# First attention layer in eleven passes, with the projections issued ahead of the numerators and seven unread products a pass

## The chip, the core and the metric

One NeuronCore of a Trainium2 chip runs the whole program. The metric is device time in microseconds (us) of one execution; lower is better. TensorE (PE in the profile; PEld is its weight load) multiplies matrices, VectorE (DVE) does elementwise work and reductions, ScalarE (ACT) does functions and copies, GpSimd (POOL) issues the indirect DMAs, SyncE (SP) issues the other DMAs. Each engine works through its own list of instructions in order and waits on semaphores that others raise. TensorE's clock is granted at one of two levels, 1.2 GHz (0.50 in the profile) or 2.4 GHz (1.00).

## The reference, cut to what matters

Four layers run on 8 sequences of 1024 tokens with 128 features, each with a layer norm ahead and a residual behind. The change lies in the first, a linear attention with 16 heads of 8 features, and in the routing of the second, a mixture of 8 experts of which each token uses two:

```python
q, k, v = proj(Wq, bq), proj(Wk, bk), proj(Wv, bv)
q_kern, k_kern = exp(q - max(q)), exp(k - max(k))          # max over the 8 features of a head
kv = einsum('bhsd,bhse->bhde', k_kern, v)                  # over the sequence
denom = einsum('bhqd,bhd->bhq', q_kern, k_kern.sum(2)) + 1e-06
y = einsum('bhqd,bhde->bhqe', q_kern, kv) / denom
x = x + y @ Wo.T + bo
...
gate = softmax(layernorm(x) @ Wg.T);  topk_val, topk_idx = top_k(gate, 2)
```

The third layer is an attention with squared causal scores, the fourth another mixture of experts. Neither is touched.

## The kernel before, in words

All of x stays in SBUF (`X`). A sequence is 8 tiles of 128 tokens. The first attention runs one body per sequence boundary (`each_pair`): in `body(i, back, front)` the back half finishes sequence i and the front half begins sequence f = i + 1. Each engine has its own `body` with its own order, and the semaphores (`a0_...`) tie them together. The bodies for i = 1 to 6 are a hardware loop; the first two and the last stand outside.

TensorE's order in a body (L1338 to L1387): numerators of sequence i (`qT` by `kvm`, the masked key-value product), transposes of the quotients `y`, output projection (a bias product with 3 rows and the weight product for each tile, helper `biased`, L1265 and L1266), transposes of `xn2` (the second layer norm's rows), transposes of `xn` (the next sequence's first layer norm), gate products (L1365), then for the next sequence 8 projections of 384 columns, with the routing's prefix sums (`routing_sums`, L1273 to L1280) behind the sixth, and last, per half sequence, the key-value products (L1384) and the transposes of the exponentiated queries. Transposes all go through L1260.

VectorE's order (L834 to L920): denominators, reciprocal, quotients (L843 to L849), statistics of the next sequence's rows (L857, L860), addition of the attention's output to `X` (L865) and its statistics (L871, L874), an inverse square root in 11 small dependent steps (`rsqrt`), the normalised rows `xn2` (L885) and `xn` (L891), then `routing`: some 25 small instructions that depend on one another (L322 to L384), between which calls of `beside(k)` put the row maximum (L904) and its subtraction (L906) for one projection tile after the other. Ahead of writing `xn2` it waits until all 16 scatters of the sequence before have landed (`a0_scat`); the same wait stands ahead of `idx`. The body ends with `kvm` (L918, L919), which the next body's numerators need.

ScalarE copies transposed blocks out of PSUM (L673), copies the values (L689), takes the exponential of a half sequence's queries and keys (L692) and that of the gate logits (L684). GpSimd scatters a sequence's rows to the experts' regions in HBM with 16 indirect DMAs (L597) once `idx` is there. When all scatters of all 8 sequences have landed, the loads of expert rows (`XT`) begin, and with them the second layer.

PSUM has 8 banks of 512 float columns. Before, numerators are in banks 5, 6, 2, 3, projections in 2 and 3, outputs in 2 and 3, transposes in 0, 1 and 5, 6, key-values in 4, gates and routing sums in 7.

Of the kernel before, what the change touches and what calls it, by code (L numbers as in the profile page):

```python
# [7 lines left out]
P = 128  # L8
D = 128
SEQS, SEQ = 8, 1024  # L10
TOKENS = SEQS * SEQ
T = SEQ // P
H, DH = 16, 8
E = 8
# [37 lines left out]
def program(nc, x_in, consts, bias_row, w_attn0, w_attn1, w_gate, w_out0, w_exp0, w_exp1, b_out0, b_out1,  # L52
# [10 lines left out]
    with ExitStack() as ctx:  # L63
# [104 lines left out]
        for name in ("const_in w_in bias_in bias_split bias_rows setup_done zeroed "  # L168
# [24 lines left out]

        def rsqrt(v, work):

            r, a, t = work[:, 0], work[:, 1], work[:, 2]
            v.tensor_scalar(r.bitcast(i32), a.bitcast(i32), 1, None, ALU.logical_shift_right)
            v.drain()
            v.tensor_scalar(r.bitcast(i32), r.bitcast(i32), -1.0, float(0x5F3759DF), ALU.mult, ALU.add)
            for _ in range(3):  # L200
                v.drain()
                v.scalar_tensor_tensor(t, r, -0.5, r, ALU.mult, ALU.mult)
                v.drain()
                v.tensor_tensor(t, t, a, ALU.mult)
                v.drain()
                v.scalar_tensor_tensor(r, t, 1.5, r, ALU.add, ALU.mult)
            v.drain()
# [37 lines left out]

        def each_sequence(eng, run):
            run(0)
            with eng.Fori(1, SEQS) as i:
                run(i)
# [47 lines left out]
        def scattered(n):  # L297

            return [(s("a0_scat"), 32 * T)] if n == 0 else [(s(f"a1_scat{t}"), 32) for t in tiles]

        def each_pair(eng, body):


            body(-1, False, True)
            body(0, True, True)
            with eng.Fori(1, SEQS - 1) as i:
                body(i, True, True)
            body(SEQS - 1, True, False)
# [7 lines left out]
        def routing(v, i, gates, beside):  # L316

# [16 lines left out]
            v.tensor_copy(xn2[:, 0:T, D + 1], lr[:, 3, :])  # L334
# [34 lines left out]
            v.tensor_tensor(pos, banks[7][:, 256:256 + T * E].rearrange("p (t e) -> p t e", e=E),  # L369
                            carry[0][:, :].unsqueeze(1).broadcast_to([P, T, E]), ALU.add)  # L370
            v.drain()
            v.tensor_tensor(carry[0][:, :], carry[0][:, :], banks[7][:, 320:320 + E], ALU.add)
# [8 lines left out]
            for signal, count in scattered(0):  # L381
                wait_earlier(v, signal, count * i)
            v.tensor_copy(idx[:, 0:T, 0], lr[:, 4, :])
            v.tensor_copy(idx[:, 0:T, 1], lr[:, 5, :]).then_inc(idx_ready, 1)  # L384
# [199 lines left out]
        def _(g):  # L584
# [8 lines left out]
            def scatter(n, i, ready):  # L593
                wait_apart(g, ready, i + 1)
                for t in tiles:
                    for c in range(2):
                        g.indirect_dma_start(xs[n], bass.IndirectOffsetOnAxis(idx[:, t, c:c + 1], 0),  # L597
                                             xn2[:, t, 0:XW], None).then_inc(s(f"a{n}_scat"), 16)
# [16 lines left out]
            def sequence(i):  # L615
                scatter(0, i, s("a0_idx"))
            each_sequence(g, sequence)
# [26 lines left out]
        def _(a):  # L644
# [24 lines left out]
            def evac_pair(src, dst, wait, i, done, per=2):  # L669

                for half in range(2):
                    a.wait_ge(wait, per * i + half + 1)
                    a.activation(dst[:, 512 * half:512 * (half + 1)], banks[src + half][:, :], ACT.Copy)\  # L673
                        .then_inc(done, 1)

            def body(i, back, front):
                if back:
                    evac_pair(0, qT, s("a0_t3"), i, s("a0_yT"))
                    evac_pair(0, qT, s("a0_t4"), i, s("a0_x2T"))
# [913 lines left out]
```

## Time and profile before

| | us |
|---|---|
| three runs, median | 1781.63 |
| lowest and highest | 1774.25, 1799.1 |
| profiled execution, its own time | 1770.11 |
| span of that execution, first to last instruction | 1768.3 |
| mean granted clock of TensorE | 0.876 |

Busy over the span: PE 1430.8 us (81%), PEld 1094.7 (62%), DVE 1031.9 (58%), ACT 736.7 (42%), POOL 711.5 (40%). A busy share over the whole span says little here, since the first attention takes only the stretch up to about 428 us; in the page's 40 slices of 44 us each, the granted clock of the first ten reads 9, 5, 5, 6, 5, 6, 5, 5, 6, 5 tenths, and 7 to 9 in all that follow. The three runs differ by 1.4% from lowest to highest.

### The profile page before, as it was taken

Reading aid. Unit: us, or ns where it says so; the run is one execution under the profiler, and the core shown is the slowest. Engines: PE = TensorE matmul, PEld = TensorE weight load, DVE = VectorE, ACT = ScalarE, POOL = GpSimd, SP = SyncE. Lnnn points to the kernel's source line nnn. Section 1 sums busy time; section 2 is a strip of 40 time slices with the busy share of each in tenths; the row PEclk is TensorE's granted clock in tenths of the full one; section 3 lists DMA queues with packets and bytes.
Section 4 is the critical chain, followed back from the end, with each engine's and each line's share of the span. In section 5 each row is a group of like instructions: output and inputs, shape, how many; then the busy total and the mean of one; then the engine's idle time right before and its main releaser. Section 6 shows DMA issues by size and latency. Waiting matters only on the chain.

```text
span 1768.3 us, 41337 instructions
## 1 busy us (share of the span) xinstructions
PE 1430.8 (81%) x13840; PEld 1094.7 (62%) x13840; DVE 1031.9 (58%) x3827; ACT 736.7 (42%) x2207; POOL 711.5 (40%) x768
## 2 busy tenths in 40 slices
PE   5777777772998884688788878788876799999998
PEld 2444445542877773455555555555565799999997
DVE  4556555552554444888888888888744222222258
ACT  1112111110222222667666666676643344444443
POOL 1033333333665553112344444444447055555510
PEclk9556565565999997799999999999987899999999
DMA  4000000003555552010111111111005577777766
GB/s 128 2 24 24 24 24 24 24 24 91 165 163 147 147 144 66 5 25 22 26 39 38 34 40 35 37 39 35 25 23 162 170 217 226 227 228 225 225 194 178
DMA packets 151514, 163.46 MB, mean 92 GB/s; under 512 B 20019, under 2 KB 122299, under 8 KB 151378
## 3 DMA queue, kind: packets, MB, share of 16 engines
q1 hardware_dynamic: 133970, 127.79, 26.1%
q0 software_dynamic: 17408, 33.87, 5.5%
q8 instruction: 84, 1.38, 0.3%
q14 instruction: 52, 0.43, 0.1%
HBM read 116.96 MB, written 46.70 MB: 93 GB/s over the span
## 4 chain that ended last, share of the span: by engine, by line
PE 40%; issue 23%; POOL 16%; ACT 8%; DVE 6%; POOLq 4%; DVEq 2%; DMA 1%; SPq 0%
PE bank L1266 11%; POOL ys L609 8%; ACT score L727 7%; POOL xs L597 4%; PE bank L1421 4%; PE bank L1401 4%; PE bank L1451 3%; PE bank L1415 3%; POOLq L214 3%; PE bank L1265 3%; POOL xs L633 2%; PE bank L1260 2%; PE bank L1314 2%; PE bank L1303 2%; PE bank L1365 1%
## 5 line engine op out<-in xcount | busy, mean ns | idle before, releaser
L1303 PE MATMUL bank<-XC,WT 128*128 128x256 f32 x1408 | 342.6, 387 | 20.1 <-DVE XC L964 20.1
L609 POOL DMA_INDIRECT ys<-YT,spot x288 | 285.0, 990 | 92.9 <-issue 92.9
L1303 PEld LDWEIGHTS bank<-XC,WT 128*128 128x128 f32 x1408 | 258.1, 193 | 55.3 <-DVE XC L964 26.6
L625 POOL TENSOR_SCALAR_AFFINE_SELECT score<-score 128x2048 f32<-128x2048 f32 x64 | 140.0, 2187 | 367.6 <-ACT score L727 367.6
L664 ACT ACTIVATE HT<-bank,WT 128x256 f32<-128x256 f32 x416 | 174.4, 470 | 232.2 <-PE bank L1303 229.6
L932 DVE TENSOR_TENSOR YT<-bank,BT 128x256 f32<-128x256 f32 x176 | 74.5, 424 | 321.5 <-DMA ys<-YT,spot 192.1
L1314 PEld LDWEIGHTS bank<-WT,HT 128*128 128x128 f32 x1664 | 202.6, 192 | 5.5
L1314 PE MATMUL bank<-WT,HT 128*128 128x128 f32 x1664 | 202.9, 275 | 0.0
L217 POOL TENSOR_TENSOR word<-word 1x1 f32<-1x1 f32 x152 | 27.9, 183 | 429.0 <-DVE idx L384 254.0
L1266 PE MATMUL bank<-WA,xnT 128*128 128x384 f32 x256 | 167.7, 748 | 0.1
L662 ACT ACTIVATE SG<-bank,WT 128x256 f32<-128x256 f32 x144 | 60.4, 471 | 218.4 <-PE bank L1303 218.4
L633 POOL DMA_INDIRECT xs<-xn,idx x128 | 127.8, 998 | 47.8 <-issue 30.9
L597 POOL DMA_INDIRECT xs<-xn,idx x128 | 124.8, 975 | 37.9 <-issue 37.9
L727 ACT ACTIVATE score<-bank 128x512 f32<-128x512 f32 x256 | 132.2, 603 | 17.6 <-PE bank L1401 17.6
L1291 PE MATMUL bank<-K,XT 128*128 128x128 f32 x352 | 71.6, 286 | 59.0 <-DMA XT<-xs 58.3
L1467 PE MATMUL bank<-K,xn 128*128 128x128 f32 x64 | 20.2, 316 | 115.0 <-ACT score L727 97.8
L1265 PEld LDWEIGHTS bank<-brow,ones 3*128 3x128 bf16 x256 | 24.0, 94 | 126.0 <-issue 68.0
L1260 PE MATMUL bank<-K,xn 128*128 128x128 f32 x128 | 33.1, 429 | 80.6 <-DVE xn L885 60.7
L673 ACT ACTIVATE qT<-bank 128x512 f32<-128x512 f32 x48 | 28.6, 597 | 163.4 <-PE bank L1260 163.2
L964 DVE COPY XC<-bank 128x256 f32<-128x256 f32 x176 | 73.4, 418 | 36.9 <-PE bank L1291 35.3
L956 DVE SCALAR_TENSOR_TENSOR HT<-bank,WT,SG 128x256 f32<-128x256 f32 x144 | 62.9, 479 | 54.7 <-ACT SG L662 54.6
L1265 PE MATMUL bank<-brow,ones 3*128 3x384 bf16 (+2 forms) x256 | 81.7, 319 | 15.2 <-ACT xnT L698 11.1
(222 smaller groups left out, 2772.2 us busy)
## 6 DMA issues: line engine op xcount, KB each, us to landing
WT<-w_exp SPq DMA_DIRECT2D x88, 514.5 KB, 3.8
XT<-xs SPq DMA_DIRECT2D x144, 130.0 KB, 2.8
WT<-w_exp SPq DMA_DIRECT2D x72, 258.5 KB, 2.7
got<-ys SPq DMA_DIRECT2D x64, 128.0 KB, 2.8
BT<-b_out SPq DMA_DIRECT2D x89, 64.0 KB, 4.1
ys<-YT,spot POOLq DMA_INDIRECT x288
X<-x_in SPq DMA_DIRECT2D x8, 512.0 KB, 4.1
xs<-xn,idx POOLq DMA_INDIRECT x256, 2.3
```

The lines of the kernel that those rows point to most:

```text
L597: g.indirect_dma_start(xs[n], bass.IndirectOffsetOnAxis(idx[:, t, c:c + 1], 0), xn2[:, t, 0:XW], None).then_inc(s(f"a{n}_scat"), 16)
L609: g.indirect_dma_start(ys[n], bass.IndirectOffsetOnAxis(spot[m][:, a_:a_ + 1], 0), YT[u][:, a_, :], None, bounds_check=2 * TOKENS - 1, oob ...
L625: g.affine_select(out=all_scores, in_=all_scores, compare_op=ALU.is_ge, fill=0.0, base=0, pattern=[[0, H], [1, P]], channel_multiplier=-1)\
L633: g.indirect_dma_start(xs[1], bass.IndirectOffsetOnAxis(idx[:, slot(i, t), c:c + 1], 0), xn2[:, slot(i, t), 0:XW], None).then_inc(s(f"a1_s ...
L664: last_ = a.activation(HT[u][:, cc, :], hp[:, c, :], ACT.Gelu_apprx_tanh, bias=bias)
L727: last = a.activation(score[:, t % 2, g, :, :].rearrange("p h c -> p (h c)"), banks[g][:, :], ACT.Square, scale=1.0 / DH)
L932: v.tensor_tensor(YT[u][:, :, :], banks[6 + u][:, 0:ROWS].rearrange("p (a d) -> p a d", d=D), bt[:, :].unsqueeze(1).broadcast_to([P, ROWS ...
L964: v.tensor_copy(XC[u], banks[u][:, 0:ROWS]).then_inc(s(f"b{n}_cols{u}"), 1)
L1265: pe.matmul(dst, ones3[:, :], brow[:, col:col + n], start=True, stop=False)
L1266: return pe.matmul(dst, lhsT, rhs, start=False, stop=True)
L1303: last = pe.matmul(hp[:, c, :], WT[m][:, P * cc:P * (cc + 1)], XC[u], start=True, stop=True)
L1314: last = pe.matmul(banks[6 + u][:, D * a_:D * (a_ + 1)], HT[u][:, c, P * a_:P * (a_ + 1)], rhs, start=(c == 0), stop=(c == chunks - 1))
```

## The change

The bodies become eleven passes, written out one after the other on all engines without a loop. In pass i (from -2 to 8) four sequences are in hand: i + 2 is normalised (`norm`), i + 1 is projected (`project`), i is attended (`attend`), i - 1 is routed (`route`). `xn2` and `idx` alternate between two halves (`turn`), with a semaphore each for the scatters (`a0_scat0`, `a0_scat1`), so that a sequence waits for the scatters of the one two before it.

TensorE issues transposes of `xn`, two projections, the numerators, transposes of `xn2` of the sequence before, and then the other projections among the transposes of `y`, output projections, gates and key-values. The output's bias is one product of 512 columns for four tiles in place of four. `warm` multiplies the identity with 512 constant columns into a bank whose content nobody reads: twice ahead of the first transposes, once ahead of the numerators, twice ahead of each half of the key-values, seven a pass. PSUM banks are given out anew: projections in 0 and 1, transposes in 2 and 3, numerators in 4 to 7, outputs in 4 and 5, gates and sums in 6, key-values in 7.

VectorE begins a pass with `kvm`, then the maxima and subtractions of two tiles, the quotients, and the routing chain with everything else laid beside it: the other maxima, the addition of attention, the statistics, the first steps of the inverse square root. It ends with the last steps of that root, `xn` and `xn2`. The separate wait instructions on GpSimd and VectorE (`wait_apart`) are plain semaphore waits in this stage.

The diff's core:

```diff
+        def passes(body):
+            for i in range(-2, SEQS + 1):
+                body(i, i + 2 < SEQS, 0 <= i + 1 < SEQS, 0 <= i < SEQS, 0 <= i - 1 < SEQS)
...
+            def scatter(i):
+                g.wait_ge(s("a0_idx"), i + 1)
+                for t in range(T * (i % 2), T * (i % 2) + T):
+                    for c in range(2):
+                        g.indirect_dma_start(xs[0], bass.IndirectOffsetOnAxis(idx[:, t, c:c + 1], 0),
+                                             xn2[:, t, 0:XW], None).then_inc(s(f"a0_scat{i % 2}"), 16)
...
+                maxima = {0: 4, 1: 5, 3: 6, 4: 7, 6: 8, 7: 9, 9: 10, 10: 11, 11: 12, 12: 13, 13: 14, 14: 15}
+                attention = {5: lambda: add_attention(0), 6: lambda: stats2(0), 8: lambda: add_attention(1),
+                             9: lambda: stats2(1), 10: lambda: moments_of(T)}
+                if attend:
+                    v.wait_ge(s("a0_kv"), i + 1)
+                    v.tensor_tensor(kvm[:, 0:D], banks[7][:, 288:288 + D], block, ALU.mult)
+                    v.tensor_scalar(kvm[:, D:D + H], ...).then_inc(s("a0_kvm"), 1)
+                early()        # maxima 0 to 3, then denominators, reciprocals, quotients
+                v.drain()
+                if route:
+                    routing(v, i - 1, banks[6][:, 288:288 + T * E].rearrange("p (t e) -> p t e", e=E), beside)
...
+                if attend:
+                    turn = T * (i % 2)
+                    if i >= 2:
+                        v.wait_ge(s(f"a0_scat{i % 2}"), 32 * T * (i // 2))
...
+                def output(half):
+                    pe.wait_ge(s("a0_yT"), 2 * i + half + 1)
+                    pe.matmul(banks[4 + half][:, :].rearrange("p (t d) -> p t d", d=D), ones3[:, :],
+                              brow[:, R_O0:R_O0 + D].unsqueeze(1).broadcast_to([3, 4, D]),
+                              start=True, stop=False, skip_group_check=True)
...
+                def keys_values(half):
+                    warm(2 + half, 2)
+                    pe.wait_ge(s("a0_exp"), 2 * f + half + 1)
+                    pe.wait_ge(s("a0_v"), T * f + 4 * half + 4)
...
+                def warm(bank, times):
+                    for _ in range(times):
+                        pe.matmul(banks[bank][:, :], ident, K[:, C_SHIFT:C_SHIFT + 4 * P], start=True, stop=True)
+                def flip_rows(half):
+                    if f > 0:
+                        pe.wait_ge(s("a0_qT"), 2 * i + half + 1)
+                    if half == 0:
+                        warm(2, 2)
+                    pe.wait_ge(s("a0_ln1"), 2 * f + half + 1)
+                    transposes(lambda t: xn[:, t, :], half, s("a0_t1"))
+                def numerators():
+                    warm(4, 1)
+                    pe.wait_ge(s("a0_kvm"), i + 1)
+                    pe.wait_ge(s("a0_qT"), 2 * i + 2)
...
+                def gates():
+                    pe.wait_ge(s("a0_y"), (T // 2) * i + 3)
...
+                flip_rows(0)
+                flip_rows(1)
+                project_tile(0)
+                project_tile(1)
+                numerators()
+                flip_x2()
+                project_tile(2)
+                gates()
+                flip_y(0)
+                project_tile(3)
+                flip_y(1)
+                output(0)
+                project_tile(4)
+                output(1)
+                keys_values(0)
+                project_tile(5)
+                if route:
+                    routing_sums(banks[6], 352, s("a0_mask"), i - 1, s("a0_pre"))
+                project_tile(6)
+                project_tile(7)
+                keys_values(1)
```

ScalarE's order follows TensorE's: `xn` copies, values 0 and 1, `xn2` copies, first `y` copy, gate exponential, value 2, second `y` copy, value 3, first exponential, value 4, first query copy, values 5 to 7, second exponential, second query copy.

## Rows read from the trace of the kernel before

**Rows 1.** Windows: microseconds, busy time and count by engine, PEclk, DMA share, GB/s.
```profile
42.20:372.60 330.40, 262.42 (x1059) 158.72 (x1058) 189.50 (x840) 63.76 (x133) 97.24 (x106) 0.61 0.06 20
```

**Rows 2.** Instructions on tile kvm: min/median/max ns, first and last start.
```profile
L918 DVE TENSOR_TENSOR kvm<-bank,K x8: 291/292/292, 42.2 to 372.6; 128x128 f32<-128x128 f32 x8
```

**Rows 3.** Chain that ended last, 201 to 247 us: start, length, what.
```profile
201.08 4.20 PE bank L1260 x16
205.28 3.21 PE bank L1365 x16
...
225.15 0.98 POOL xs L597
...
244.22 2.31 DMA xs<-xn,idx
```

**Rows 4.** Windows again, short stretches, for the granted clock (third number from the end).
```profile
208.40:224.40 16.00, 16.00 (x48) 5.76 (x48) 9.54 (x39) 2.87 (x8) 0.00 (x0) 0.50 0.00 0
226.87:240.50 13.63, 10.24 (x65) 7.58 (x63) 8.70 (x37) 2.91 (x5) 10.28 (x12) 1.00 0.15 49
155.20:158.60 3.40, 3.06 (x12) 2.15 (x12) 3.36 (x14) 1.20 (x2) 0.00 (x0) 0.50 0.00 0
158.61:162.00 3.39, 3.39 (x24) 2.65 (x24) 0.45 (x2) 1.43 (x3) 0.00 (x0) 1.00 0.00 0
281.50:283.50 2.00, 2.00 (x8) 1.27 (x7) 1.93 (x15) 0.60 (x1) 1.39 (x3) 0.50 0.10 33
```

**Rows 5.** Windows, one whole body of before, kvm to kvm (DVE is the third engine).
```profile
228.72:275.68 46.96, 36.29 (x153) 22.21 (x152) 27.18 (x120) 9.14 (x19) 15.65 (x17) 0.64 0.07 23
```

**Rows 6.** Timeline, VectorE: start, length, instruction, count [idle before it].
```profile
230.60 0.19 DVE L843 TENSOR_SCALAR den<-bank 128x32 f32<-128x32 f32 x1 [0.30 <-PE bank L1346]
...
233.14 0.76 DVE L849 TENSOR_TENSOR y<-bank,den 128x256 f32<-128x256 f32 x2
...
199.08 0.18 DVE L204 TENSOR_TENSOR rs<-rs 128x16 f32<-128x16 f32 x1
199.33 0.17 DVE L206 SCALAR_TENSOR_TENSOR rs<-rs 128x16 f32<-128x16 f32 x1
...
199.92 2.14 DVE L885 TENSOR_SCALAR xn<-X,mv,rs 128x128 f32 x8
```

**Rows 7.** Timeline, TensorE at granted clock 1.00.
```profile
39.72 0.60 PE L1260 MATMUL bank<-K,qk 128*128 128x128 f32 x4
...
227.53 1.15 PE L1384 MATMUL bank<-val,qk 128*128 128x129 f32 x8
...
229.32 2.22 PE L1346 MATMUL bank<-kvm,qT 128*128 128x144 f32 x16 [0.20 <-DVE kvm L919]
...
48.08 0.49 PE L1266 MATMUL bank<-WA,qT 128*128 128x128 f32 x2
...
855.98 0.33 PE L1265 MATMUL bank<-brow,ones 3*128 3x384 bf16 x1
856.24 0.91 PE L1266 MATMUL bank<-WA,xnT 128*128 128x384 f32 x2
```

**Rows 8.** Groups by line and form, 29 to 425 us: busy us, mean ns.
```profile
L904 DVE TENSOR_REDUCE mx<-bank 128x32 f32<-128x256 f32 x62 | 26.3, 425 | 46.1 <-PE bank L1266 46.1
L906 DVE TENSOR_TENSOR qk<-bank,mx 128x256 f32<-128x256 f32 x62 | 25.7, 414 | 1.5
L692 ACT ACTIVATE qk<-qk 128x1024 f32<-128x1024 f32 x16 | 16.8, 1048 | 0.0
L673 ACT ACTIVATE qT<-bank 128x512 f32<-128x512 f32 x48 | 28.6, 597 | 163.4 <-PE bank L1260 163.2
```

**Rows 9.** Timeline, the last sequence's routing chain and the first expert load.
```profile
398.06 0.22 DVE L327 TENSOR_REDUCE lr<-lg 128x8 f32<-128x64 f32 x1 [0.32 <-ACT lg L684]
...
404.15 0.17 DVE L383 CAST idx<-lr 128x8 int32<-128x8 f32 x1 [0.49 <-issue]
...
428.36 0.42 SPq L485 DMA_DIRECT2D XT<-xs  x1
```

More of the change, by code:

```diff
@@ L297, in scattered @@
         def scattered(n):
[L299 to L308, printed above, removed]
+            return [(s(f"a0_scat{u}"), 16 * T) for u in range(2)] if n == 0 else [(s(f"a1_scat{t}"), 32) for t in tiles]
+        def passes(body):
+            for i in range(-2, SEQS + 1):
+                body(i, i + 2 < SEQS, 0 <= i + 1 < SEQS, 0 <= i < SEQS, 0 <= i - 1 < SEQS)
         def spread(a):
@@ L380, in routing @@
             v.drain()
[L381 to L384, printed above, removed]
+            v.tensor_copy(idx[:, turn:turn + T, 0], lr[:, 4, :])
+            v.tensor_copy(idx[:, turn:turn + T, 1], lr[:, 5, :]).then_inc(idx_ready, 1)
             beside(14)
@@ L613, in send_all @@
                 every_group(g, n, send_group)
-            def sequence(i):
-                scatter(0, i, s("a0_idx"))
-            each_sequence(g, sequence)
+            for i in range(SEQS):
+                scatter(i)
             send_all(0)
@@ L696, in _ @@
+            passes(body)
             experts(0)
@@ L921, in body @@
-                v.drain()
-            each_pair(v, body)
+                v.drain()
+                for k in range(5, 12):
+                    if norm or attend:
+                        root(k)
+                        v.drain()
+                if norm:
+                    for t in tiles:
+                        last = v.tensor_scalar(xn[:, t, :], X[:, T * g2 + t, :], mv[:, t, 0:1],
+                                               rs[:, 0, t:t + 1], ALU.subtract, ALU.mult)
+                        if t % 4 == 3:
+                            last.then_inc(s("a0_ln1"), 1)
@@ L924, in experts @@
+                v.drain()
+            passes(body)
             def experts(n):
@@ L1254, in _, with transposes @@
         def _(pe):
-            def transposes(src, bank0, i, per, ready, done, halves=range(2)):
-                for half in halves:
-                    pe.wait_ge(ready, per * i + per * (half + 1) // 2)
-                    for t in range(4):
-                        last = pe.transpose(banks[bank0 + half][:, P * t:P * (t + 1)], src(4 * half + t), ident)
-                    last.then_inc(done, 1)
+            def transposes(src, half, done):
+                for t in range(4):
+                    last = pe.transpose(banks[2 + half][:, P * t:P * (t + 1)], src(4 * half + t), ident)
+                last.then_inc(done, 1)
             def biased(dst, lhsT, rhs, col, n):
@@ L1337, in _, with body @@
             pe.wait_ge(s("setup_done"), 1)
[L1338 removed]
+            def body(i, norm, project, attend, route):
                 f = i + 1
[L1340 to L1372 removed]
@@ new lines, in flip_x2 @@
+                def flip_x2():
+                    if not route:
+                        return
+                    turn = T * ((i - 1) % 2)
+                    for half in range(2):
+                        pe.wait_ge(s("a0_ln2"), 2 * (i - 1) + half + 1)
+                        if project:
+                            pe.wait_ge(s("a0_xT"), 2 * f + half + 1)
+                        elif attend:
+                            pe.wait_ge(s("a0_qT"), 2 * i + half + 1)
+                        transposes(lambda t: xn2[:, turn + t, 1:D + 1], half, s("a0_t4"))
@@ L1390, in _ @@
+                project_tile(6)
+                project_tile(7)
+                keys_values(1)
+            passes(body)
             experts(0)
```

334 lines of the change are left out of this document (175 added, 159 removed), and 4 rows, old and new, of the table S.

## The prediction

> **What bounds the kernel now.** I read the stretches first, then the chain of waits, then single bodies in order of time. From the first `kvm` to the last, 330 of the 1768 us pass at a mean granted clock of 0.61 [rows 1]; eight `kvm` lie 47.2 us apart ((372.6 - 42.2) / 7) [rows 2]. Nothing behind the first expert load is edited. So the prediction is one question: how long is a pass in place of 47.2, and what do its first and last passes add?
>
> The chain of a body [rows 3]: sixteen transposes 4.2, gates 3.2, eight projections of 2.0 each (16.00 for the eight, rows 4) with the routing laid between them, then sixteen scatters from 225.15, whose last landing (244.22 + 2.31) releases the next `xn2`. Two loops close here: projections at the low clock, and scatters that must land before the rows may be overwritten. VectorE is busy 27.2 of 47.0 us [rows 5], so no engine is full.
>
> The clock: TensorE was busy 16.00 of 16 us through eight projections, at 0.50 all the time. In every body it rose within the K/V products behind them, here at 226.87 (one row stands for the eight); once it also rose behind twelve transposes in 3.4 us. In three of eight bodies it had fallen again before the output products, behind gaps of about 1 us at the quotients (one row, 281.50, stands for the three) [rows 4].
>
> **The pass, step by step, at clock 1.00.** VectorE's list keeps its 120 instructions less three small waits: 27.2 us [rows 5]. About 40 drains cost 0.07 each where nothing is awaited (steps of 0.25 for instructions of 0.18, rows 6): 2.7. So 29.9, plus what it awaits.
>
> *Start.* Clock zero is the first half of `xn`. The last subtraction lies 3.0 us before it (seven root steps of 0.25, half of 2.14 [rows 6], a little more). From there ScalarE's value copy and exponential take 1.3 [rows 8] and the second K/V half with its transposes 1.15 + 0.5 [rows 7]: TensorE is free at about 0. Two products come first. Their price is in no row: a pair of 128 columns takes 0.49 and one of 384 takes 0.91 [rows 7], so 0.21 per 128 columns, 0.84 for a 512-column product in a row of others; bounds 0.8 and 1.21 (0.91 in proportion). I take 0.85, near the slope, since they follow one another, and 1.7 at 0.50. Then four transposes 0.6, ScalarE's copy 0.6 [rows 8] and hand-over 0.1, two projections 2.3 (0.33 + 0.91 less overlap each), one product 0.85, two numerator groups 1.3 (230.60 less 229.32) [rows 6, 7]: the second denominator at 7.4. VectorE has ended `xn2` at 3.3, `kvm` at 3.8 and the maxima and subtractions of two tiles (0.84 a tile [rows 8]) at 5.6 unless projections are late: it waits 1.8. Products on this path: 2.5 us.
>
> *Gates.* Quotients are done 3.3 later (230.60 to 233.90 [rows 6]), at 10.7. TensorE: numerators end 8.3, `xn2` transposes 9.5, a projection 10.6, gates 1.6 (half of 3.21 [rows 3]), 12.2: VectorE waits 1.6. The exponential stands on ScalarE behind the copy of transposed `y`: 0.6 + 0.6 + 0.3 against 0.95 of VectorE's work, so 0.5 more. What this queueing delays is the whole routing chain.
>
> *Behind.* Laid side by side, the other maxima, additions and statistics find their projection or output done, the sixth tile's with 0.6 to spare; the products before the first K/V half end as its exponential does. Before the second half TensorE stands idle for some 3 us.
>
> Sum: 29.9 + 1.8 + 1.6 + 0.5 = **33.8 us**, all at 1.00. Straight-line code in place of a loop: I take 0; bounds are a gain of 0.5 a pass (one register wait less) and a loss of 0.5 (the one idle "issue" of 0.49 in rows 9). GpSimd's scatter (20.0 us, 225.15 to 244.22 plus one) runs beside the pass and is waited for two passes later: nothing, unless a pass were under 21. No other DMA moves.
>
> **What the clock takes.** Two places lower it. The 3 us idle before the second K/V half: between the gaps of 1 us that let it fall in 3 of 8 and the long idle of every body that always did, I take 3 in 4; about 3.7 us of work then run at half speed on the start's path, 1.85 more. The gates (16 narrow products in 1.6 us, little else): like the quotient gaps, 3 in 8; then two transposes, two projections and both outputs at half speed (some 6 us more) make the sixth projection late by 5. So 33.8 + 1.4 + 1.9 = **37.1**. Bounds: 33.8 (never), 40.7 (both always).
>
> **The ends.** First `kvm` before: 42.2, eight projections at 0.50. Now the first K/V half has 3.4 us of products ahead with three projections behind it, and VectorE also norms the second sequence (statistics, root, 2.14 [rows 6]): 47, between 41 (at 1.00) and 48. The first attending pass has no routing, so 31 (37.1 less 2.1 of gate waits, 1.9, some 5 of the 6.3 us chain [rows 9], plus 2.9 for the sixth projection, now early on VectorE's list). Five full passes. The next has no normalisation, 4.4 less. From the eighth `kvm` to the seventh `idx`: 1.8 + 3.3 + 1.6 + 0.5, chain 5, additions and statistics 4.3, and a clock that is mostly low: 21, between 18 and 23. Then GpSimd is the bound: the eighth `idx` comes 16 us later, within the scatter before it, so two scatters follow one another, 0.5 + 2 x 20.3, and 3 to the first load.
>
> End of the stage = 47 + 31 + 5 x P + (P - 4.4) + 21 + 41.1 + 3 = 138.7 + 6 P. P = 37.1 gives 361.3 against 428.4 [rows 9]: **67 us less**. The profiled execution took 1770.1, 11.5 under the median shown, and would take 1703; against the median 1781.6 the prediction is **1714**. No difference at P = 48.3; 2% (35.6 us) at P = 42.3 and 54.2.
>
> The Trainium skill, "TensorE: Matmul & The Clock Gate", section "Why this matters for your kernels", advises to keep TensorE continuously busy to get past the low clock. By it every long busy stretch here would run at 1.00 and the time would be that of rival A. The trace disagrees: 16.00 us of busy projections stayed at 0.50 [rows 4].
>
> **Rivals.**
> *A. The clock holds.* No fall: P = 33.8, first `kvm` 41, 30, 18: 41 + 30 + 169 + 29.4 + 18 + 44.1 = 331.5, or **1685**. For: seven dense products where TensorE waits, and the rise in every body behind K/V products. Against: the 3 us idle. 0.14.
>
> *B. It falls at the gates and the two products before the first K/V half do not bring it back.* From the gates on TensorE then has, at 0.50: gates 3.2, transposes of `y` 2.1, five projections 10, outputs 6.8 (double of 8 x 0.42), products 6.8, K/V and transposes 3.3, sums 1: 33.2 against 21.6 available, 11.6 late. P = 45.4, the end at 411, **1764**, within 2%. For: projections did not raise the clock. Against: K/V products raised it in all eight bodies [rows 4], and the new products leave fewer gaps. 0.20.
>
> *C. The clock stays low, the products are a burden, and it ends slower.* TensorE's list at 0.50: eight projections 16, 32 transposes at 4.2 / 16 each 8.4, outputs 6.8, numerators and K/V 9.0, gates 3.2, sums 1, products 7 x 1.7 = 11.9: 56 a pass, TensorE the bound. Its place is the start: 3.4 us of products ahead of transposes that VectorE awaits. End: 48 + 51.6 + 5 x 56 + 51.6 + 23 + 44.1 = 498, or **1851**. It decides once P passes 48.3, that is, when most of the list runs at 0.50. For: the mean clock of 0.61 now. Against: the rise behind twelve transposes [rows 4]. 0.11.
> The same page, section "Part 4: PE-mode transpose", says that transposes do not count as busy and do not bring the full clock; by it the 32 transposes would leave the clock low, towards this rival. The trace disagrees: twelve of them alone stood ahead of the rise at 158.61 [rows 4].
>
> **The numbers.** Main case (P up to 42.3) 0.55, A 0.14, B 0.20, C 0.11. What a measurement here can tell from no change is about 2%, a little more than the runs' spread of 1.4%. The main case and A are faster: 0.69. B is within: 0.20. C is slower: 0.11. The range reaches from just under A (a start without waits for projections, 1 us a pass) to just above B, leaving out C and little else: 1678 to 1770. The main case's own bounds, P 34 to 42, are 1696 to 1744.
>
> **What would show it.** The middle `kvm`-to-`kvm` distances near 37 where now 47.2, the first near 31; mean clock from 42 us on between 0.75 and 0.9; the first expert load near 361; `xn2` no longer waiting for a landing; VectorE's idle time before `den` and before the first routing reduction, together about 4 us a pass; two scatters back to back at the end. Wrong if the clock stays near 0.6, if maxima wait for the sixth projection in every pass, or if VectorE's unwaited part is far from 30.

## The result, and the profile after

Four runs of the changed kernel gave 1660.58 to 1667.38 us, median **1664.68**; the kernel before, on the same chip, has a median of 1780.84 over four. The ratio is 0.933, with a 95% interval of 0.9259 to 0.9402: faster, by 116 us. The forecast was 1714, and its range ended at 1678; so the sign was right, and the size was outside the range, on the good side. In the runs further down, executions more than 1.5% above the fastest of the same kernel are called slow and enter no ratio; e3 and e14, with half of them slow or more, have none, and the profiles of e3 and e5 are of slow executions.

In the two profiled executions, whose spans differ by 106.3 us, all of it lies ahead of the first expert load: 321.43 us where it was 428.36 [rows 9], 106.9 less. What follows took 1340.6 us in the profiled execution (1662.0 less 321.4) and 1339.9 before. That makes the first expert load, in a profile, the clean measure of the edited stage, and I use it below.

The windows of the kernel after, to be held against [rows 1, 5] (columns as there): one full pass, the whole stretch of passes, and the stretch behind it, in which the last sequences are finished and GpSimd's scatters are left.

```profile
106.51:137.13 30.62, 27.96 (x161) 17.63 (x159) 25.09 (x118) 8.60 (x19) 15.46 (x17) 1.00 0.11 36
...
48.00:263.50 215.50, 195.41 (x1091) 122.80 (x1090) 172.00 (x785) 59.50 (x131) 84.94 (x89) 1.00 0.09 28
263.50:331.00 67.50, 20.61 (x118) 17.02 (x118) 22.87 (x111) 4.59 (x9) 38.45 (x40) 0.50 0.28 84
```

A pass of 30.62 us stands where a body of 46.96 was, and the granted clock is 1.00 throughout, not 0.64. VectorE is busy 25.09 us of it (27.18 before) with two instructions fewer. TensorE, at 27.96 with the products, is even fuller; which of the two sets the pass is what the experiments are for.

The instructions on tile kvm, for [rows 2]; all eight starts are 46.5, 75.4, 106.5, 137.1, 168.3, 198.6, 229.3 and 257.5.

```profile
L937 DVE TENSOR_TENSOR kvm<-bank,K x8: 291/292/292, 46.5 to 257.5; 128x128 f32<-128x128 f32 x8
```

Five full passes last 30.3 to 31.1 us, mean 30.8 ((229.28 - 75.43) / 5); the one before them 29.0, the one after 28.2.

Two parts of the chain that ended last, within one pass, for [rows 3]:

```profile
107.95 0.86 PE bank L1438 x2
108.81 1.98 PE bank L1458 x16
...
112.84 1.95 PE bank L1483 x16
...
130.93 0.95 ACT qk L660
131.93 1.16 PE bank L1429 x8
133.09 0.44 PE bank L1306 x4
133.52 1.72 PE bank L1438 x4
135.24 0.45 PE bank L1306 x4
```

The scatters are gone from it. In their place the chain goes through exponential, second K/V half and then two of the unread products (L1438, where `x4` and `x2` are the records of two products and of one), and again through the one ahead of the numerators. The products are on the path.

VectorE's waits in the next pass, for [rows 6] (start, length, instruction, in brackets the idle time before it and its releaser):

```profile
138.69 0.42 DVE L893 TENSOR_REDUCE mx<-bank 128x32 f32<-128x256 f32 x1 [0.68 <-PE bank L1312]
...
140.53 0.19 DVE L838 TENSOR_SCALAR den<-bank 128x32 f32<-128x32 f32 x1 [0.30 <-PE bank L1458]
...
145.53 0.23 DVE L300 TENSOR_REDUCE lr<-bank 128x8 f32<-128x64 f32 x1 [1.71 <-PE bank L1483]
...
146.79 0.22 DVE L305 TENSOR_REDUCE lr<-lg 128x8 f32<-128x64 f32 x1 [0.41 <-ACT lg L681]
```

These four are all that VectorE awaits in a pass: 3.10 us. Behind 146.79 nothing is awaited up to the next `kvm`; this pass and the first full one hold one more idle of 0.42 to 0.43 us each, which the profile puts down to "issue" and to no other engine.

TensorE's timeline around the second K/V half, for [rows 7]:

```profile
128.42 1.88 PE L1438 MATMUL bank<-K 128*128 128x512 f32 x4
131.93 1.16 PE L1429 MATMUL bank<-val,qk 128*128 128x129 f32 x8 [1.63 <-ACT qk L660]
132.92 0.60 PE L1306 MATMUL bank<-K,qk 128*128 128x128 f32 x4
133.36 1.88 PE L1438 MATMUL bank<-K 128*128 128x512 f32 x4
135.08 1.04 PE L1306 MATMUL bank<-K,xn 128*128 128x128 f32 x8
```

Two products take 1.88 us at full clock, 0.94 each. Those at 128.42 end inside a wait for the exponential, of which 1.63 us is still left. Those at 133.36 stand ahead of transposes that VectorE will await.

The end of the stage, for [rows 9]: GpSimd's first scatter of the last sequence but one, its last scatter, and the first expert load.

```profile
276.60 0.96 POOL L573 DMA_INDIRECT xs<-xn,idx  x1 [3.64 <-DVE idx L360]
...
317.79 0.96 POOL L573 DMA_INDIRECT xs<-xn,idx  x1 [0.30 <-issue]
321.43 0.42 SPq L461 DMA_DIRECT2D XT<-xs  x1
```

Two sequences' scatters follow one another for 42.2 us, and no later pass covers them.

### The profile page after: what moved, and what is told of

It reads as the page before. It is cut to its first block, busy times and chain, and to the rows that moved or that the text cites. A ratio compares the mean times of both kernels' runs of the same rounds, so it can differ in the third digit from the quotient of the medians.

```text
span 1662.0 us, 41053 instructions
## 1 busy us (share of the span) xinstructions
PE 1369.5 (82%) x13904; PEld 1061.5 (64%) x13904; DVE 1021.2 (61%) x3824; ACT 734.5 (44%) x2207; POOL 707.5 (43%) x760
## 4 chain that ended last, share of the span: by engine, by line
PE 33%; issue 25%; POOL 16%; ACT 9%; DVE 9%; POOLq 4%; DVEq 2%; DMA 1%; SPq 0%
POOL ys L585 10%; ACT score L724 7%; PE bank L1312 6%; PE bank L1540 4%; PE bank L1520 4%; PE bank L1534 4%; PE bank L1570 3%; POOLq L199 3%; POOL xs L608 2%; PE bank L1311 2%; POOL xs L573 2%; POOL word L202 1%; PE bank L1438 1%; PE bank L1552 1%; DVE X L1060 1%
## 5 line engine op out<-in xcount | busy, mean ns | idle before, releaser
L1312 PE MATMUL bank<-WA,xnT 128*128 128x384 f32 x256 | 125.4, 574 | 0.3
L1586 PE MATMUL bank<-K,xn 128*128 128x128 f32 x64 | 20.1, 313 | 115.2 <-ACT score L724 97.7
L1012 DVE COPY XC<-bank 128x256 f32<-128x256 f32 x176 | 73.4, 418 | 42.3 <-PE bank L1337 40.4
L1586 PEld LDWEIGHTS bank<-K,xn 128*128 128x128 f32 x64 | 9.1, 142 | 130.6 <-issue 109.0
L1337 PEld LDWEIGHTS bank<-K,XT 128*128 128x128 f32 x352 | 42.3, 144 | 77.3 <-DMA XT<-xs 71.0
L1075 DVE SCALAR_TENSOR_TENSOR recs<-recs 128x2 f32<-128x2 f32 x73 | 88.7, 1216 | 0.9
L1534 PE MATMUL bank<-score,vpad 128*32 128x128 f32 x2048 | 79.3, 302 | 0.3 <-DVE X L1183 0.3
```

The lines of the kernel that those rows point to most:

```text
L1075: v.scalar_tensor_tensor(e2, e1, -0.5 / scale, r, ALU.mult, ALU.mult)
L1312: return pe.matmul(dst, lhsT, rhs, start=False, stop=True)
L1337: last = pe.transpose(banks[u][:, P * a_:P * (a_ + 1)], XT[m][:, a_, 1:D + 1], ident)
L1534: last = pe.matmul(banks[6][32 * g:32 * g + 32, 0:P], vpad[:, t, g, 32 * hh:32 * hh + 32], score[:, t % 2, g, hh, :], start=(hh == 0), sto ...
```

## The experiments

Two theories at first. *Order*: the passes and the second half of `xn2` and `idx` bring the gain, since they let VectorE's list run nearly without a wait; the products matter little. *Clock*: the gain is the clock, and the products hold it. The table has every kernel run: the median of its runs, the ratio to the kernel before on the same chip with its 95% interval, the first expert load and the five distances between the second and the seventh `kvm` in its profile (the full passes). The five differ among themselves and repeat: 31.08, 30.62, 31.12, 30.33 and 30.70 us in the changed kernel, the same within 0.02 in e7. So a pass is compared below with the pass of the same number.

| kernel | median us | ratio | first load | passes |
|---|---|---|---|---|
| before | 1780.84 | | 428.4 | 44.0 to 48.4 |
| after | 1664.68 | 0.933 (0.9259 to 0.9402) | 321.4 | 30.3 to 31.1 |
| e7 after, again | 1665.0 | 0.9451 (0.9378 to 0.9524) | 321.6 | 30.3 to 31.1 |
| e1 no products | 1667.44 | 0.9425 (0.9361 to 0.949) | 319.6 | 30.1 to 30.8 |
| e2 start products only | 1706.99 | 0.9591 (0.9474 to 0.9707) | 350.2 | 32.8 to 38.3 |
| e3 K/V products only | 1688.2 | | 325.0 | 29.6 to 33.4 |
| e4 one buffer | 1788.66 | 1.0136 (1.0059 to 1.0212) | 447.5 | 47.8 to 52.9 |
| e5 before, with products | 1780.14 | 1.0044 (0.9991 to 1.0096) | 435.7 | 47.8 |
| e8 statistics early | 1668.84 | 0.9475 (0.9358 to 0.9593) | 321.9 | 30.3 to 31.6 |
| e9 early, no products | 1662.71 | 0.9373 (0.928 to 0.9466) | 315.1 | 28.3 to 29.8 |
| e10 statistics twice | 1677.53 | 0.9493 (0.9411 to 0.9574) | 340.7 | 31.8 to 35.4 |
| e11 as e9 | 1663.2 | 0.9398 (0.9331 to 0.9465) | 318.6 | 28.1 to 31.2 |
| e12 early, K/V products | 1678.95 | 0.9494 (0.9431 to 0.9558) | 323.0 | 28.9 to 33.6 |
| e13 early, two products | 1671.49 | 0.939 (0.9294 to 0.9486) | 311.8 | 27.7 to 33.4 |
| e14 two products | 1665.11 | | 312.5 | 29.1 to 31.7 |
| e15 as e13 | 1665.29 | 0.9338 (0.9226 to 0.9449) | 315.5 | 27.7 to 33.4 |

The unedited rest behind the first load took 1334 to 1371 us in these profiled executions (1674.6 less 340.7 in e10, 1693.6 less 323.0 in e12). So the totals don't tell stages apart that differ by 10 us; the first load does.

**e1: all seven products left out.**

```diff
-                    warm(2 + half, 2)
...
-                    if half == 0:
-                        warm(2, 2)
...
-                    warm(4, 1)
```

> All seven unread products are left out of the changed kernel, all else stays. Theory 'clock': they hold the granted clock at 1.00; without them it falls in TensorE's waits, the pass grows from 30.7 to 33 to 37 us, and the time to 1680 to 1705 us, with a mean clock under 0.8 between 48 and 263 us. Rival 'order': the pass is VectorE's list (25.1 busy, 2.4 in small gaps, 3.1 awaited) and TensorE has time to spare; the products change nothing or cost up to 1 us a pass: 1655 to 1668 us.

The stage ends 1.8 us earlier than with the products, though the clock falls in every pass. Windows of e1, a fall and a whole pass:

```profile
98.00:104.80 6.80, 4.79 (x21) 4.21 (x21) 6.05 (x29) 2.45 (x5) 4.95 (x5) 0.50 0.12 39
...
135.40:166.24 30.84, 25.12 (x146) 17.50 (x147) 24.93 (x118) 8.90 (x20) 15.84 (x17) 0.89 0.12 38
```

What the fall covers, on VectorE and on TensorE of e1:

```profile
100.84 2.14 DVE L955 TENSOR_SCALAR xn<-X,mv,rs 128x128 f32<-128x128 f32 x8
102.90 0.16 DVE L963 COPY xn<-K 128x8 f32<-128x8 f32 x1
102.97 2.19 DVE L965 TENSOR_SCALAR xn<-X,mv,rs 128x128 f32<-128x128 f32 x8
105.26 0.29 DVE L937 TENSOR_TENSOR kvm<-bank,K 128x128 f32<-128x128 f32 x1
105.46 0.23 DVE L938 TENSOR_SCALAR kvm<-K,bank 128x16 f32<-128x16 f32 x1
105.94 0.42 DVE L893 TENSOR_REDUCE mx<-bank 128x32 f32<-128x256 f32 x1 [0.24 <-PE bank L1312]
107.05 0.43 DVE L893 TENSOR_REDUCE mx<-bank 128x32 f32<-128x256 f32 x1 [0.68 <-PE bank L1312]
```

```profile
100.01 2.06 PE L1428 MATMUL bank<-val,qk 128*128 128x129 f32 x8 [3.39 <-ACT qk L660]
101.86 1.06 PE L1306 MATMUL bank<-K,qk 128*128 128x128 f32 x4
102.72 2.01 PE L1306 MATMUL bank<-K,xn 128*128 128x128 f32 x8
104.66 0.40 PE L1311 MATMUL bank<-brow,ones 3*128 3x384 bf16 x1
```

The K/V half (2.06 for 1.16) and the transposes of `xn` (2.01 for 1.04) run at half speed, in part beside VectorE's 4.3 us of normalising. What is left of the fall VectorE awaits at the first two maxima of the pass: 0.24 and 0.68 us here, 5.0 us in the five full passes together (the line below gives the wait in total, how often, and the longest). In e14 further down, where the start products are out too and the clock holds at a pass's start, it awaits nothing there.

```profile
DVE mx L893 <- PE bank L1312: 5.0, 9, 0.7
```

That is the fall which the prediction priced at 1.85: 1.0 us a pass in this kernel. The changed kernel awaits as much at its start, behind the start products (0.68 and 0.30 in the lines above); so the two come to about the same time. The products did not bring the gain. Whether the clock did is another question: without them it is still at 0.91 from 48 to 253 us, where before it was 0.61 [rows 1].

**e2 and e3: only the three products at the start, or only the four ahead of the K/V halves.**

```diff
e2: -                    warm(2 + half, 2)
e3: -                    if half == 0:
    -                        warm(2, 2)
    ...
    -                    warm(4, 1)
```

> Only the four products ahead of the key-value halves are left out. Theory 'clock' as I had it in the prediction: TensorE idles for about 5 us ahead of the second half and the clock falls there in every pass, which puts the start of the next pass at 0.50: a pass of 33 to 35 us, 1675 to 1695 us. Rival 'order': 1660 to 1668 us.

> Only the two products ahead of the first transposes and the one ahead of the numerators are left out. They stand on the path to VectorE's maxima and denominators, which wait 1.0 us a pass. If the four others hold the clock, the pass gets up to 1.0 us shorter: 1657 to 1663 us. If these three are needed for the clock, it falls at a pass's start and the time is 1675 to 1695 us.

The start products alone are worse than none, by 30.6 us of stage, and worse than either theory's forecast. The clock falls ahead of the second half, and the start products run in that fall (the first two take 3.23 us for 1.88). VectorE's first maximum of the pass from 111.05 to 144.34 waits 2.60 us for it, its other waits are those of the changed kernel, and the pass takes 33.29 us where the changed kernel's takes 30.62.

```profile
114.08 0.43 DVE L893 TENSOR_REDUCE mx<-bank 128x32 f32<-128x256 f32 x1 [2.60 <-PE bank L1312]
```

So the same fall that cost 1.0 us in e1 costs 2.7 here (1.7 to 2.7 in the three full passes without a fall behind the gates). The next pass of e2 has a second fall, behind the gates; its window, and that of the fall:

```profile
155.60:169.30 13.70, 13.70 (x47) 9.12 (x46) 9.50 (x47) 3.14 (x8) 1.80 (x2) 0.50 0.05 16
144.34:182.68 38.34, 34.07 (x153) 22.25 (x152) 25.48 (x118) 8.81 (x19) 15.76 (x17) 0.72 0.09 30
```

Here are passes as the prediction had them, 37 and more. In e3 the first full pass, all at 1.00, lasts 29.60, where the changed kernel's takes 31.08: the three start products cost 1.5 us there. The second, with a fall behind the gates and a mean clock of 0.85, lasts 33.4.

**e4: the passes with a single half of `xn2` and `idx`.**

```diff
...
-                    turn = T * (i % 2)
-                    if i >= 2:
-                        v.wait_ge(s(f"a0_scat{i % 2}"), 32 * T * (i // 2))
+                    turn = 0
+                    if i >= 1:
+                        v.wait_ge(s(f"a0_scat{(i - 1) % 2}"), 32 * T * ((i + 1) // 2))
...
```

> The changed kernel with one half of xn2 and idx for all sequences, so that xn2 of a sequence waits for the scatters of the one just before it. Theory 'order': scatters start at idx, 20.2 us long with 2.3 to land, and xn2 is wanted some 5 us after idx: VectorE stops for 17 to 18 us in each of seven passes, and the time is 1770 to 1795 us, the whole gain gone. Theory 'clock': the gain is TensorE's clock, and a wait of VectorE in which the products stand costs less than half of that: under 1730 us.

VectorE's timeline of e4 shows the wait that comes back:

```profile
222.16 0.17 DVE L963 COPY xn<-K 128x8 f32<-128x8 f32 x1 [16.55 <-DMA xs<-xn,idx]
```

The 16 scatters begin only when this pass's `idx` is there, late in the pass; the last landing is waited for 16.55 us, and a pass is 48 us again. The new order without the second half is worth nothing. The second half in the old order was not tried; VectorE of the kernel before waited for landings only three times, 3.6 us in all:

```profile
DVE word L217 <- DMA xs<-xn,idx: 3.6, 3, 1.6
```

So in the old order the landings were hardly awaited, and little could have been gained there by this wait alone; with the new order it is 16.55 us a pass.

**e5: the kernel before, with unread products ahead of its numerators (1), its `xn2` transposes (6) and each K/V half (2).**

```diff
+                def warm(bank, times):
+                    for _ in range(times):
+                        pe.matmul(banks[bank][:, :], ident, K[:, C_SHIFT:C_SHIFT + 4 * P], start=True, stop=True)
...
+                    warm(5, 1)
...
+                    warm(0, 6)
...
+                    warm(half, 2)
```

> The kernel before with eleven unread products of 512 columns in TensorE's waits and nothing else: one ahead of the numerators, six ahead of the transposes of xn2, two ahead of each key-value half. Theory 'clock is worth much by itself': the body's chain loses the half-speed share of transposes, gates and eight projections (23.4 us to about 13), kvm to kvm falls from 47.2 to 37 to 39 us, first expert load near 355 us, 1690 to 1705 us. Rival 'order and buffers alone': the scatter wait and VectorE's list keep the body at 44 to 48 us, the time within 20 us of before.

A body of e5:

```profile
94.99:142.78 47.79, 44.09 (x175) 23.77 (x174) 26.96 (x121) 9.16 (x19) 15.86 (x18) 0.75 0.07 23
```

The mean clock is 0.75 instead of 0.64 [rows 5], TensorE is busy 44.09 us instead of 36.29, and the body is 0.6 us longer than the mean of before. Products in the order of before bring nothing. This does not show what the clock alone would be worth there: the products lie on its path, and the eight projections still run at 0.50, as before.

```profile
168.03:184.00 15.97, 15.97 (x47) 5.76 (x47) 9.55 (x40) 2.95 (x9) 0.00 (x0) 0.50 0.00 0
```

**e7: the changed kernel once more.**

> The changed kernel itself, unaltered, beside the others on one chip, to set them against: pass 30.7 us, first expert load near 321 us, 1655 to 1668 us.

Median 1665.0, first load 321.6, the clock at 1.00 from 34.3 to 263.0 us. The stage repeats within 0.2 us.

**e8 and e9: the statistics of the coming sequence behind the quotients, in VectorE's wait for the gates; with the products, and without.**

```diff
+                    if norm:
+                        stats1()
...
-                    if norm and k == 2:
+                    if norm and k == 2 and not attend:
```

> The changed kernel with the statistics of the next sequence's rows (eight instructions, 1.63 us) moved from inside the routing chain to right behind the quotients, where VectorE waits 1.7 us for the gates. If VectorE's list sets the pass, it becomes 29.1 us and the time falls by 8 us (five such passes); if TensorE's list sets it (27.7 busy of 30.7), the pass stays at 30 or more and the time within 3 us.

> The same move with all seven unread products left out. The kernel without products had a pass of 30.2 us although the clock fell once a pass. Theory 'VectorE's list': 28.7 us and a first expert load near 312 us, 6 to 10 us less than the kernel without products. Rival: TensorE, at the low clock for longer once its gaps are shorter or longer, becomes what VectorE waits for, and the pass stays at 30 us or more.

If VectorE's list sets the pass, filling its wait of 1.71 us should shorten it by as much. With the products the stage did not move (321.9). VectorE's timeline of e8 shows why:

```profile
115.48 0.22 DVE L300 TENSOR_REDUCE lr<-bank 128x8 f32<-128x64 f32 x1 [0.16 <-PE bank L1485]
...
125.59 0.42 DVE L893 TENSOR_REDUCE mx<-bank 128x32 f32<-128x256 f32 x1 [1.11 <-PE bank L1314]
```

The wait for the gates is down to 0.16, and a new one of 1.11 stands at the sixth tile's maximum: its projection is queued on TensorE behind the two products of the first K/V half. Without products the load came at 315.1 (e9) and 318.6 (e11, the same kernel again).

> The kernel without any of the seven products and with the statistics of the coming sequence moved into VectorE's wait for the gates (the same kernel as e9), once more. 'VectorE's list': the first expert load again at 313 to 317 us, 4 to 8 us ahead of the changed kernel, and 1645 to 1672 us in all. Rival 'chance': the 315.1 of the first look was one execution's, and the load comes at 319 to 323 as in the changed kernel.

318.6 lies between the two theories' numbers. The two profiles are 2.8 and 6.3 us ahead of the changed kernel, and 1.0 and 4.5 ahead of e1, which differs from them by the move alone; their falls of the clock differ, and so do two executions of one kernel, by 3.5 us.

**e10: eight more instructions in VectorE's list, whose results nothing reads.**

```diff
                     for t in tiles:
                         v.bn_stats(stats[:, t, :], X[:, T * g2 + t, :])
+                    for t in tiles:
+                        v.bn_stats(stats[:, T + t, :], X[:, T * g2 + t, :])
```

> The changed kernel with eight more instructions on VectorE in each pass that normalises a sequence: the statistics of its eight tiles are taken a second time into slots that nothing reads (1.63 us for eight in the changed kernel's timeline). Theory 'VectorE's list': a pass lasts as long as VectorE's instructions stand back to back, so the starts of the kvm product move from 30.7 to about 32.3 us apart, and the first expert load from 321.4 to 331 to 335 us. Rival 'TensorE's list': with the products TensorE is busy for 27.96 of a pass's 30.62 us and is the bound; VectorE has room, and the starts stay 30.5 to 31.2 us apart and the load within 2 us of 321.4.

A pass of e10 in which the clock held:

```profile
178.84:211.07 32.23, 28.29 (x161) 17.56 (x159) 26.68 (x126) 8.60 (x19) 15.35 (x17) 1.00 0.10 34
```

32.23 us where the changed kernel's fourth pass takes 30.33; the second, also at 1.00, takes 31.83 for 30.62. That is 1.9 and 1.2 more, with 1.63 added; VectorE's four waits stayed as they were. So VectorE's list with those waits sets the pass, and TensorE, as full as it looks, does not. The load came at 340.7, later than either theory said: the clock also fell, for 10.2 us in the pass of 35.4. That the longer list brings this on is not shown; there is one profile of e10.

**e12 and e13: statistics early (the move of e8), with the four K/V products, or with the two ahead of the second half alone.**

```diff
e12: -                    if half == 0:
     -                        warm(2, 2)
     ...
     -                    warm(4, 1)
e13: besides
     -                    warm(2 + half, 2)
     +                    if half == 1:
     +                        warm(3, 2)
```

> The statistics moved into the wait for the gates, and of the seven products only the two ahead of each K/V half. 'VectorE's list': the products ahead of the second half stand in TensorE's wait of 1.6 to 3.4 us for the exponential and cost nothing; the two ahead of the first half (1.88 us) make VectorE's next maximum wait about 1.1 us instead of 0.6; starts 29.3 to 30.0 us apart, the load at 316 to 320 us. Rival 'clock': what the clock's falls cost in the kernel without products is more than that; with the clock at 1.00 for the whole pass the starts are 28.2 to 29.0 us apart and the load comes at 310 to 314 us.

> The statistics moved into the wait for the gates, and of the seven products only the two ahead of the second K/V half, where TensorE waits for the exponential in any case. 'VectorE's list': they cost nothing, and since the falls that they may prevent lie mostly under VectorE's normalising work, they bring little: starts 28.3 to 29.3 us apart, the load at 312 to 316 us against 315.1 without any. Rival 'clock': every fall is worth its 2 us or more; with one fewer in a pass the starts are under 28 us apart and the load comes before 308 us.

e12 missed both forecasts: its first pass of 28.9 us at 1.00 is faster than VectorE's list was said to allow, and falls make the others 30.5 to 33.6. e13 has the shortest stage of all, 311.8, just under the first theory's numbers. Its passes are 27.7 to 28.8, but for one of 33.4.

**e14 and e15: only those two products in the changed kernel's own order, and e13 again.**

```diff
e14: -                    warm(2 + half, 2)
     +                    if half == 1:
     +                        warm(3, 2)
     ...
     -                    if half == 0:
     -                        warm(2, 2)
     ...
     -                    warm(4, 1)
```

> The changed kernel with two of its seven products in a pass, those ahead of the second K/V half, where TensorE waits for the exponential in any case. 'The products cost': a pass in which the clock holds lasts as in the run with the statistics moved (27.7 us) plus the gates' wait of 1.55 us that moving them had taken away, 29.0 to 29.5 us, and passes with a fall at the gates last 33 to 38; the first expert load comes at 312 to 325 us, by how many fall. Rival 'floor': the products cost nothing and 30.7 us is the floor of VectorE's work and waits; passes with the clock held last 30.4 to 31.0 us.

> The same kernel as e13, once more: statistics moved, and the two products ahead of the second K/V half alone. 'The products cost': again passes of 27.5 to 28.3 us where the granted clock stays at 1.00 and 32 to 35 where it falls for 10 us or more over the gates; the first expert load at 305 to 316 us. Rival 'floor': the 27.7 us were chance, and most passes last 29.5 us or more at 1.00.

Windows of e14, a pass at 1.00 and one with a fall at the gates:

```profile
161.28:190.52 29.24, 24.34 (x150) 15.84 (x151) 24.80 (x118) 8.71 (x19) 14.94 (x17) 1.00 0.11 35
...
190.52:222.26 31.74, 28.51 (x150) 18.30 (x151) 25.02 (x118) 8.92 (x19) 15.36 (x17) 0.84 0.11 34
```

Windows of e15, a pass at 1.00, one with a fall of 13.7 us, and that fall:

```profile
73.91:101.59 27.68, 24.23 (x150) 15.81 (x151) 24.84 (x118) 8.71 (x19) 5.09 (x6) 1.00 0.03 11
...
188.74:222.13 33.39, 30.17 (x150) 19.82 (x151) 25.17 (x118) 8.92 (x19) 15.39 (x17) 0.80 0.10 33
...
195.30:208.90 13.60, 13.60 (x47) 9.23 (x46) 8.22 (x40) 3.12 (x7) 5.31 (x6) 0.50 0.10 30
```

VectorE's waits in that long pass of e15:

```profile
202.07 0.69 DVE L854 TENSOR_TENSOR X<-X,bank 128x512 f32<-128x512 f32 x1 [1.00 <-PE bank L1416]
...
204.07 0.42 DVE L893 TENSOR_REDUCE mx<-bank 128x32 f32<-128x256 f32 x1 [0.94 <-PE bank L1314]
...
210.26 0.42 DVE L893 TENSOR_REDUCE mx<-bank 128x32 f32<-128x256 f32 x1 [2.66 <-PE bank L1314]
```

This settles how a pass divides. With five of the seven products out and the clock at 1.00, the first and the fourth full pass of the changed kernel's order take 29.58 and 29.24 us, for 31.08 and 30.33: the five cost 1.1 to 1.5 us a pass. In the first pass all of it is the three start products (29.60 in e3, which keeps the two ahead of the first half). Moving the statistics takes 1.9 more there, 27.68, and then the two ahead of the first half do cost: 28.91 in e12. A long fall that begins at the end of the gates costs 33.39 less 27.68, 5.7 us, in e15 (13.7 us at 0.50) and 31.74 less 29.24, 2.5 us, in e14 (10 us), through outputs and projections that VectorE then awaits. These two are held against a pass of another number, for want of the same at 1.00, and so hold within some 0.4 us. e14's stage is 8.9 us shorter than the changed kernel's, e13's 9.6, and e15's, the same kernel as e13, 5.9; in the medians of the whole program none of it shows, and none of these kernels is shown to be faster than the changed one.

So it is shown that the products bring nothing here (e1), that the second half of `xn2` and `idx` is needed (e4), and that VectorE's list with its waits sets the pass (e10). It is not shown how much of the gain comes through the clock that the new order holds even without products, since no run has this order at the clock of before; the nearest is e2's pass of 38.34 us at 0.72.

## Why the prediction was wrong in size

The direction and the mechanism held: the chain of waits lost its scatter, `xn2` waits for no landing, VectorE's list runs from `kvm` to `kvm`, and two scatters stand bare at the end. The forecast end of the stage, 361.3, was 39.9 us late; five full passes at 37.1 instead of 30.8 make 31.6 of it, the seventh pass 4.5 (32.7 to 28.2), the first attending one 2.0 (31 to 29.0). Point by point:

- **What the clock takes: the step that failed.** Forecast 3.3 us a pass; in the changed kernel it took nothing, with no fall from 48 to 263.5 us. What failed is the chances, 3 in 4 and 3 in 8. They came from bodies of before, without the products that now stand where TensorE idled; those ahead of the second half leave 1.63 us idle, where I had 3. Without the products ahead of the K/V halves, the clock falls there in every full pass (e1, e2). The prices were of the right size. The fall ahead of the second half, put at 1.85, costs 1.7 to 2.7 where the start products follow it (e2) and 1.0 where they are out (e1). The fall at the gates, put at 5, costs 2.5 in e14 and 5.7 in e15, with the long wait at a projection, as written.
- **VectorE's floor: the term mis-sized next.** Forecast 29.9; the pass less its four waits is 27.5 (30.62 less 3.10). I added all drains (2.7) to the busy time of before (27.18). But busy time itself fell to 25.09, though the lengths of its instructions add up to nearly the same (32.9 us in a body of before, 32.5 in a pass after, with two instructions fewer): where nothing is awaited, an independent instruction is recorded as starting before the one ahead of it ends (`kvm`'s second instruction ahead of the end of its first, in e1), and before, a wait stood ahead of most maxima. The gaps that remain are 2.4.
- **Waits.** Forecast 1.8 + 1.6 + 0.5; measured 0.98 (0.68 and 0.30), 1.71 and 0.41. The gates and the exponential were right. The start was too long by 0.8.
- **The products on the path.** Forecast 0.85 each and 2.5 a pass; measured 0.94 each, and the five that are not under the wait for the second exponential cost 1.1 to 1.5.
- **Straight-line code at 0**: two of the five full passes hold an idle of 0.43 that is put down to "issue", the others none. That is within the bounds of 0.5 either way; no run tells the loop from the straight line.
- **The ends.** First `kvm` 47, measured 46.5. From the eighth `kvm` to the seventh `idx` 21, measured 18.7 (257.51 to 276.2). Scatters and load 44.1, measured 45.3. With the measured pass the forecast's own formula gives 138.7 + 6 x 30.8 = 323.5, against 321.4: the formula was sound, its P was not.
- **From the stage to the total.** I added the 11.5 us by which the profiled execution of before lies under its median. The changed kernel's profiled execution, 1663.88, lies at its median. So some 9.5 of the 49 us are this step, and not the kernel.

**The rivals.** A, the clock that holds, is what happened, and it had been given 0.14; its 33.8 a pass had the same floor and start, so its 1685 was too long as well. A fall at the gates or just behind them, as in B, occurs in e2, e3, e8, e10, e12, e13, e14 and e15, but not in the changed kernel, and no pass of these reached B's 45.4. C did not occur: the mean clock from the first `kvm` on rose from 0.61 [rows 1] to 1.00.

The advice in the Trainium skill, "TensorE: Matmul & The Clock Gate", section "Why this matters for your kernels", to keep TensorE continuously busy is what the products carry out, and in so far the trace agrees: 1.00 in every pass, against 0.89 in the pass of e1 shown. The time did not follow: 321.4 with, 319.6 without.

Why the products of e13 and e15 hold the clock for 126 or 82 us and then lose it, with the same instructions in each full pass, stays open.

## What to carry to other kernels

Work out the pass from the list of the engine that has most to do there and add only what this list awaits; a full neighbour (27.96 of 30.62 us here) is no bound if that list never waits for it. Price a lower clock by how much longer the other engine waits for it: a fall ahead of the second K/V half cost 1.0 us, 1.7 to 2.7 where unread products ran in it, and one at the gates 2.5 to 5.7. Unread products belong only where TensorE waits longer than they last; the five elsewhere cost 1.1 to 1.5 us a pass here and brought no gain in time.

## What the runs showed of the hardware

- A product of 512 float columns in a row of its like takes 0.94 us at a granted clock of 1.00 (1.88 for two, in the changed kernel).
- Filling TensorE with products while it would otherwise wait kept the granted clock at 1.00 for over 200 us, twice (after and e7). With two instead of seven a pass it held for 126 us in e13 and 82 in e15 (from the first projection that takes 0.91 us, at 40.4 and 38.5, to 166.4 and 120.2), then fell and rose again.
- Recorded spans of neighbouring independent VectorE instructions overlap by 0.08 to 0.09 us (105.26 and 0.29 long, next at 105.46, in e1), so their busy time is less than the sum of their lengths.
- The granted clock of a profile can read 1.00 up to the first change that it records: in that of the changed kernel it does from 0 us on, but the projection at 30.11 takes 1.65 us, and one at 37.57 takes 0.91. Up to there the length of a product tells the clock.
